# One core: the order of three neighbouring streams in a cross-attention and FFN kernel (output product, masks, NF4 dequantisation)

### What does this kernel compute?

```python
# x: (8, 128, 512); ctx: (8, 128, 512); 32 query heads, 8 kv heads, head size 128
def xattn(query, key, value, mask, Wq, Wk, Wv, Wo):
    q, k = rope(query @ Wq), rope(key @ Wk);  v = value @ Wv
    logits = 30 * tanh(q k^T * 0.0884 / 30)
    weights = softmax(where(mask, logits, -1e30))
    return (weights @ v).reshape(b, t, 4096) @ Wo
def nf4_quant_dequant(w):                  # blocks of 64 values
    absmax = max(abs(block));  n = block / absmax
    return NF4_CODE[searchsorted(bounds, n)] * absmax     # 15 bounds, 16 codes
def ffn(x, w1, w2, w3):
    dq1, dq2, dq3 = map(nf4_quant_dequant, (w1, w2, w3))
    return (silu(x @ dq1.T) * (x @ dq2.T)) @ dq3.T
x = x + xattn(layernorm(x), ctx, ctx, mask, Wq, Wk, Wv, Wo)
x = x + ffn(layernorm(x), w1, w2, w3)
```

### What does the change do?

It does five things. In each loop step the output product of step j-1 stands ahead of the transposes of step j, and VectorE adds that product to `y` and forms the low part of step j's rows after its NF4 adds. The ring of sign masks has five buffers for chunks 1 to 10, and ScalarE writes the masks of the next step. The NF4 adds follow one schedule over loop and FFN, two places a step or a little more, with other buffers for the last chunks. Between the V units and the loop, the first logits and the first mask product stand earlier, and the normalisation of chunk 1 later. In the start, the load of `x` and of the first NF4 chunk is issued by ScalarE's queue, and low parts 12 and 14 are formed by VectorE instead of GpSimd. The last masks and adds of the last chunk stand behind the first `w3` tile.

```diff
@@ schedule @@
-        FIRST_POOL = (0, 3, 6, 8, 10, 12, 14, 16, 18, 20, 22, 24, 26)
+        FIRST_POOL = (0, 3, 6, 8, 10, 16, 18, 20, 22, 24, 26)
-            return range(15 * v // 13, 15 * (v + 1) // 13) if v < 13 else range(0)
+            return range(15 * (v - 3) // 11, 15 * (v - 2) // 11) if 3 <= v < 14 else range(0)
+        def nf_before(slot):
+            if slot <= 56:
+                return max(0, slot - 2) * 116 // 54
+            if slot <= NSTEP:
+                return 116 + (0, 1, 2, 3, 4, 6, 8, 10, 12)[slot - 56]
+            return min(128 + 2 * (slot - NSTEP), 16 * 11)
+        def nf_adds(slot):
+            at = range(nf_before(slot), nf_before(slot + 1))
+            return [(1 + p // 16, p % 16 - p % 16 // 13) for p in at if p % 16 != 12]
+        def nf_signs(slot):
+            return [(c, i) for c, i in nf_adds(slot + 1) if c < 11] + [(c, i) for c, i in nf_adds(slot) if c == 11]
+        def nf_mask(c, i):
+            n = 15 * c + i
+            return nfq[:, n % 5, :] if 0 < c < 11 else nfp[:, n % 2, :]
@@ sync @@
-                if v == 14:
-                    nf_store(0)
...
+            nf_store(0)
@@ tensor @@
+                    if v == 15:
+                        logits(0)
                     q_unit(u)
...
+                    if j > 0:
+                        out_unit(j - 1)
                     pe.wait_ge(an_done, j + 1)
                     wait(pe, at_lo, j)
                     transpose4(trp, lambda g: nrm[:, b % 2, g * 128:(g + 1) * 128]).then_inc(at_done, 1)
-                    if j > 0:
-                        out_unit(j - 1)
@@ scalar @@
-                wait(act, nf_acc, n - 1)
-                nc.scalar.activation(nfp[:, n % 2, :], nf_bufs(c)[0][:, :], ACT.Sign, bias=bnd[:, i:i + 1])\
+                wait(act, nf_acc, n - 4 if 0 < c < 11 else n - 1)
+                nc.scalar.activation(nf_mask(c, i), nf_bufs(c)[0][:, :], ACT.Sign, bias=bnd[:, i:i + 1])\
...
+                if n == 9:
+                    act.dma_start(y[:, :, :], x_d.rearrange("b s d -> s b d")).then_inc(x_in, 16)
@@ vector, loop step @@
-                    if j > 1:
-                        add_out(j - 2)
                     dve.wait_ge(av_done, j + 1)
...
+                    adds = nf_adds(j)
+                    before = max(1, len(adds) - 1)
+                    for c, i in adds[:before]:
+                        nf_add(c, i)
...
+                    if j > 0:
+                        add_out(j - 1)
                     dve.wait_ge(at_hi, j + 1)
                     nc.vector.tensor_tensor(atl[:, j % 4, :], trp[:, :], as_f32(ath[:, j % 4, :]),
@@ vector and scalar, w3 tiles @@
+                if 1 <= n < 3:
+                    for c, i in nf_adds(NSTEP + 2 * HT + n - 1):
+                        nf_add(c, i)
@@ gpsimd @@
             for u in range(AHEAD):
+                if u == 5:
+                    mask(0)
                 query_rope(u)
...
                 if u == 3:
                     nf_rescale(0)
-            nf_normalise(1)
+            mask(1)
```

More of the change, by code:

```diff
@@ L103, in build @@
         qT = sb("qT", [128, 2, G, 512])
+        with ExitStack() as ffn:
+            nfw = sb("nfw", [128, CH], f32, ffn)
         wqh = sb("wqh", [128, G, KT, 128], f32r)
@@ L115, in build @@
         atl = sb("atl", [128, 4, 512], f32r)
+        with ExitStack() as loop:
+            nfq = sb("nfq", [128, 5, CH], u8, loop)
         vst = sb("vst", [128, 4, 512])
@@ L242, in nf_values, with nf_prepares, nf_finished @@
         def nf_values(v):
-            return range(15 * v // 13, 15 * (v + 1) // 13) if v < 13 else range(0)
+            return range(15 * (v - 3) // 11, 15 * (v - 2) // 11) if 3 <= v < 14 else range(0)
         def first_query(v):
             return {8: 0, 10: 1, 12: 2, 13: 3, 14: 4, 15: 5}.get(v)
[L250 to L258, removed]
+        def nf_before(slot):
[7 more added lines that the diff above has]
+            return [(1 + p // 16, p % 16 - p % 16 // 13) for p in at if p % 16 != 12]
+        def nf_prepares(slot):
+            return [c for c in range(2, 12) if nf_before(slot) <= 16 * c - 20 < nf_before(slot + 1)]
+        def nf_finished(slot):
+            return [c for c in range(1, 12) if nf_before(slot) < 16 * c <= nf_before(slot + 1)]
+        def nf_signs(slot):
[3 more added lines that the diff above has]
+            return nfq[:, n % 5, :] if 0 < c < 11 else nfp[:, n % 2, :]
         def wt_bank(n):
@@ L288, in nf_load @@
             def nf_load(c):
-                if c == 1 or c == NKV + 1:
-                    sp.wait_ge(nf_above, 15 * c)
-                elif c > 1:
+                if c == 1:
+                    sp.wait_ge(nf_above, 15)
+                else:
                     sp.wait_ge(nf_out, nf_stored(c - 2))
@@ L375, in head @@
                 last = kv == NKV - 1
[L376 to L413, removed]
+                for b in range(B):
+                    j = 8 * kv + b
+                    head_piece(j + 3)
+                    if b == 0 and kv > 0:
+                        wait(sp, av_done, j)
+                        sp.dma_start(vcur[:, 4:8, 0:DH], vs_d[kv, 1]).then_inc(v_in[1], 16)
+                    if b == 4 and not last:
+                        wait(sp, av_done, j)
+                        sp.dma_start(vcur[:, 0:4, 0:DH], vs_d[kv + 1, 0]).then_inc(v_in[0], 16)
+                    query_swap(j + AHEAD)
+                    if b in (1, 5) and not last:
+                        wait(sp, logits_done, j + 3)
+                        sp.dma_start(kcur[:, b // 4, :], ks_d[kv + 1, b // 4]).then_inc(k_in[b // 4], 16)
+                    for c in nf_finished(j - 2):
+                        nf_store(c)
+                    for c in nf_finished(j - 3):
+                        if c < NKV - 1:
+                            nf_load(c + 2)
+                    if j == 1:
+                        nf_load(2)
+                    if last and b == 2:
+                        sp.wait_ge(proj_done, NK + NUNIT)
+                        nf_load(NKV + 1)
+                    if last and b == 3:
+                        sp.wait_ge(nf_out, nf_stored(NKV - 1))
+                        for n in range(4):
+                            weights_in(n)
@@ L434, in _ @@
             for n in range(4, 2 * HT):
-                if n == 15:
+                if n == 16:
                     nf_store(NKV + 1)
-                if n == 17:
+                if n == 18:
                     nf_load(NKV + 3)
@@ L534, in _, with logits @@
                     first_transposes(u - 10)
+            def logits(j):
+                kv, h, s = j // B, j % B // 4, j % 4
+                if s == 0:
+                    pe.wait_ge(roped, NK + 8 * kv + 4 * h + 4)
+                    pe.wait_ge(k_in[h], 16 * kv + 16)
+                wait(pe, tanh_done, j)
+                nc.tensor.matmul(lgp[:, :], kcur[:, h, s * 128:(s + 1) * 128],
+                                 qT[:, h, :, s * 128:(s + 1) * 128], start=True, stop=True).then_inc(logits_done, 1)
             for v in range(16):
@@ L700, in nf_above_bound @@
                 n = 15 * c + i
-                wait(act, nf_acc, n - 1)
-                nc.scalar.activation(nfp[:, n % 2, :], nf_bufs(c)[0][:, :], ACT.Sign, bias=bnd[:, i:i + 1])\
+                if n == 15:
+                    for k in range(4):
+                        act.wait_ge(v_out[k], 64)
+                wait(act, nf_acc, n - 4 if 0 < c < 11 else n - 1)
+                nc.scalar.activation(nf_mask(c, i), nf_bufs(c)[0][:, :], ACT.Sign, bias=bnd[:, i:i + 1])\
                     .then_inc(nf_above, 1)
@@ L753, in _ @@
                     first_hi(n)
-                for i in nf_values(v):
+                for i in nf_values(v + 1):
                     nf_above_bound(0, i)
@@ L770, in head @@
                     j = 8 * kv + b
-                    bounds = nf_head(kv, b)
-                    for i in bounds[0:1]:
-                        nf_above_bound(kv + 1, i)
+                    signs = nf_signs(j)
+                    for c, i in signs[0:1]:
+                        nf_above_bound(c, i)
                     if not last:
@@ L777, in head @@
                         weights(j + 2)
+                    for c, i in signs[1:]:
+                        nf_above_bound(c, i)
                     act.wait_ge(at_done, j + 1)
@@ L837, in _ @@
                     hidden_hi(n - 1)
-                for c, i in nf_ffn(n):
-                    nf_above_bound(NKV + 1 + c, i)
+                for c, i in nf_signs(NSTEP + n):
+                    nf_above_bound(c, i)
             hidden_hi(2 * HT - 1)
-            for c, i in nf_ffn(2 * HT):
-                nf_above_bound(NKV + 1 + c, i)
             for n in range(HT):
@@ L848, in _ @@
                     act.wait_ge(gate_done, 2 * HT)
+                if 1 <= n < 3:
+                    for c, i in nf_signs(NSTEP + 2 * HT + n - 1):
+                        nf_above_bound(c, i)
```

(60 more changed lines are left out.)

14 lines of the change are left out of this document (5 added, 9 removed).

### What did one profiled run look like?

One profiled execution on the slowest core, in us unless ns is written; L12 is line 12 of the kernel. 1 busy time (PEld: TensorE's weight loads), 2 busy tenths in 40 slices (PEclk: granted clock), 3 DMA queues, 4 the chain that ended last, 5 costly groups with the idle time before them and its releaser, 6 DMA issues.

```text
span 914.8 us, 10681 instructions
## 1 busy us (share of the span) xinstructions
PE 818.3 (89%) x3806; PEld 650.5 (71%) x3806; DVE 669.7 (73%) x743; ACT 466.7 (51%) x571; POOL 446.3 (49%) x272
## 2 busy tenths in 40 slices
PE   6688893999999999999998998997779797994998
PEld 4576782677788777777886776775567686883886
DVE  3777752788888898888887987888766589698120
ACT  4014742565565656555655655655332576677100
POOL 1645056556857758659659568474102223253000
PEclk9899997999999999999999999999799999998999
DMA  9564735333433423435325234213013013120210
GB/s 328 151 188 140 209 92 169 90 81 93 144 92 90 126 79 114 123 81 155 81 70 167 58 92 144 57 48 101 1 32 133 24 35 114 32 76 23 84 58 35
DMA packets 63540, 91.75 MB, mean 100 GB/s; under 512 B 6784, under 2 KB 30464, under 8 KB 63488
## 3 DMA queue, kind: packets, MB, share of 16 engines
q1 hardware_dynamic: 63488, 91.07, 34.1%
HBM read 51.00 MB, written 19.07 MB: 77 GB/s over the span
## 4 chain that ended last, share of the span: by engine, by line
PE 51%; POOL 15%; DVE 13%; DMA 8%; issue 6%; ACT 5%; SPq 2%; POOLq 0%; DVEq 0%; ACTq 0%
POOL qT L1149 6%; PE bank L463 5%; PE bank L465 4%; PE bank L464 4%; DMA sw<-cs_loop 4%; PE bank L558 4%; PE bank L497 3%; PE bank L499 3%; PE bank L498 3%; PE bank L481 3%; PE bank L482 3%; PE bank L483 3%; PE avp L569 3%; DMA sw<-cs_start 3%; PE trp L470 2%
## 5 line engine op out<-in xcount | busy, mean ns | idle before, releaser
L1149 POOL TENSOR_TENSOR qT<-cs_loop,sw 128x512 f32<-128x512 f32 x58 | 92.6, 1597 | 104.9 <-DMA sw<-cs_loop 99.8
L763 ACT ACTIVATE eb<-bank 128x512 f32<-128x512 f32 x64 | 38.3, 598 | 194.4 <-PE bank L558 194.4
L890 DVE SCALAR_TENSOR_TENSOR nfa<-nfp,nfa 128x1408 f32<-128x1408 uint8 x56 | 106.8, 1907 | 32.5 <-ACT nfp L702 31.2
L890 DVE SCALAR_TENSOR_TENSOR nfv<-nfp,nfv 128x1408 f32<-128x1408 uint8 x56 | 106.5, 1902 | 28.0 <-ACT nfp L702 26.8
L1215 POOL TENSOR_TENSOR eb<-eb,maskf 128x512 f32<-128x512 f32 x64 | 91.1, 1425 | 62.4 <-ACT eb L765 62.4
L702 ACT ACTIVATE nfp<-nfv,bnd 128x1408 uint8<-128x1408 f32 x75 | 107.0, 1460 | 20.4 <-POOL nfv L1165 15.8
L497 PE MATMUL bank<-woh,ath 128*128 128x512 f32 x256 | 109.4, 427 | 0.0
L481 PE MATMUL bank<-xh,wqh 128*128 128x512 f32 x256 | 106.5, 416 | 0.0
L499 PE MATMUL bank<-woh,atl 128*128 128x512 f32 x256 | 103.2, 403 | 0.0
L498 PE MATMUL bank<-wol,ath 128*128 128x512 f32 x256 | 103.0, 402 | 0.0
L890 DVE SCALAR_TENSOR_TENSOR nfx<-nfp,nfx 128x1408 f32<-128x1408 uint8 x42 | 79.9, 1902 | 30.2 <-ACT nfp L702 30.2
(11 more groups left out here) (134 smaller groups left out, 1814.4 us busy)
## 6 DMA issues: line engine op xcount, KB each, us to landing
sw<-cs_loop SPq DMA_DIRECT2D x116, 128.0 KB, 2.3
stage<-wq_pieces SPq DMA_DIRECT2D x32, 256.0 KB, 2.9
stage<-wo_pieces SPq DMA_DIRECT2D x32, 256.0 KB, 2.9
stage<-dq_scratch SPq DMA_DIRECT2D x32, 256.0 KB, 3.2
sw<-cs_start SPq DMA_DIRECT2D x44, 128.0 KB, 2.4
ks_scratch<-qT SPq DMA_DIRECT2D x16, 256.0 KB, 2.3
vs_scratch<-vst SPq DMA_DIRECT2D x16, 256.0 KB, 3.3
kcur<-ks_scratch SPq DMA_DIRECT2D x16, 256.0 KB, 3.2
```

The source lines that it names most:

```text
L890: op = nc.vector.scalar_tensor_tensor(acc[:, :], nfp[:, n % 2, :], STEPS[i], acc[:, :], ALU.mult, ALU.add)
L1149: nc.gpsimd.tensor_tensor(dst, products(ru, slot)[:, 0, :], sw[:, slot, :], ALU.add).then_inc(roped, 1)
```

### How fast was the old version?

| what | value |
|---|---|
| median of the timed runs | 916.22 us |
| the profiled execution: its own time / its span | 916.73 us / 914.8 us |
| granted TensorE clock, mean | 0.962 |
| TensorE busy | 818.3 us (89%) |
| VectorE busy | 669.7 us (73%) |
| ScalarE busy | 466.7 us (51%) |
| GpSimd busy | 446.3 us (49%) |
| one NF4 add on VectorE (L890), mean | 1.90 us |
| one 128x512 mask product on GpSimd (L1215), mean | 1.43 us |
| one query rope sum on GpSimd (L1149), mean | 1.60 us |

### What happened to the run time?

The edit saved 2.9% of the run time.

The kernel after the change takes 888.34 us (median of 4 runs, 886.28 to 891.12) beside 915.12 us for the kernel before in the same runs: a ratio of 0.9714, 95% interval 0.967 to 0.9758. The profiled execution took 886.28 us, its span is 884.5 us (914.8 before), and the mean granted clock rose from 0.962 to 0.977.

The account below looks back on a forecast made before the run. The prediction took TensorE to bound the kernel, so only its standing time could be won: 916.2 - 12 - 4 - 8 - 2 + 2 - 5 = 887 us, 8 times in 10 between 874 and 904.

Parts of the forecast that it names:

- The first mask product, 12 us off: Ahead of step 0: TensorE's 13.6 us standstill until GpSimd's first mask product mostly goes, 12 us off.
- The transposes' wait for normalised rows, 4 us off in the loop and 8 in the last head: Loop and last head: output product's twelve matmuls cover nearly all of the transposes' 17.9 us wait; 4 and 8 us off.
- VectorE's longer step as the strongest way to a loss: Loop: VectorE waits for each output product, 0.4 us in each of 56 steps, about 926 us; slower overall given 0.09.
- 2 us off for the rope sums: Logits' wait of 12.5 us for the query rope mostly stays; 2 us off.
- 2 us on for the heavier VectorE: Loop: two adds a step instead of 1.875 cost VectorE 0.24 us a step; with later low parts, 2 us added.
- The w3 wait, 5 us off: First down product: TensorE's 11.7 us wait for the low part of w3, now ahead of the last adds; 5 us off.

### Why the prediction of the time was right, and which of its steps were not

The forecast was 887 us and the kernel took 888.3. That the total came so near is luck, as large errors cancel. By the profiles, what lies ahead of step 0 became 22.3 us shorter (12 forecast), the last head 14.3 (8 forecast) and the FFN 11.0 (5 forecast, and in another place), while steps 0 to 56 became 17.3 us longer where 4 were to be gained.

**Main cause of the gain.** Handing over earlier from the V units to step 0 gives most: with this part alone (first logits and first mask product earlier, normalisation of chunk 1 and store of chunk 0 later) the kernel took 903.2 us, 0.9818 of before, some 17 us (11 to 23 by the interval). The rest comes from a pair. With the output product ahead of the transposes alone the kernel took 952.8 us (1.0373); with the new NF4 stream alone (five mask buffers, masks written one step ahead, one schedule of adds) 927.5 us (1.0102); with everything but the new order 911.0 us (0.9921). Together they belong to 888.3 us (0.9714), so the order, harmful alone, is worth 19 us beside the stream. If the hand-over (0.9818) and the start (0.9963) multiply, 0.7% is left for the pair, about as much as the interval of the hand-over alone is wide to each side; the pair was not run by itself.

**The first mask product, 12 us off.** The forecast took 12 us off because the first logits and the first mask product come earlier and the store of chunk 0 later. It was right in mechanism, a little small: TensorE's wait of 13.6 us for it fell to under 1 us, and in the profiles the stretch from the first query unit to step 0 fell from 52.4 to 38.2 us.

**The transposes' wait for normalised rows, 4 us off in the loop and 8 in the last head.** It did go, from 17.9 to 3.2 us, and the last head fell from 73.6 to 59.3 us. But in steps 0 to 56 of the kernel before it was only 1.9 us, so 4 could not be won there; 16.0 us of it lay in the last head, where a new wait of 4.5 us for a low part of the gate weights took some of the gain back. What the forecast did not see is what makes this possible. With the order alone, each step is closed into a circle: ScalarE's mask behind the copy of the rows, VectorE's add of it, the sum into `y`, the low part, the output product, the next transposes, 8.4 us round where a step has 7.7 us of matmuls. Putting that one mask ahead of the copy brought 952.8 down to 920.4 us. In the change the masks are written one step ahead into the ring of five, so a mask behind the copy is no longer the one that VectorE adds next: with the later masks of a step put back behind the copy there, the circle did not return (882.6 us). The forecast named VectorE's longer step as the strongest way to a loss, at 926 us if it came; it is real, but its cause is the mask on ScalarE, and the stream defuses it.

**The loop: 2 us off for the rope sums, 2 us on for the heavier VectorE.** This is the step that failed. Steps 0 to 56 became 17.3 us longer (450.1 to 467.3), with the same 438 us of matmul work. The forecast took 2 us off the logits' wait for rope sums and priced the two adds a step as time of VectorE. VectorE had room: between 160 and 600 us its adds, without the first of each chunk, stood 62.4 us for masks before and at most 0.4 us after. The wait for rope sums grew, in this stretch from 9.8 to 17.4 us, and waits of 8.9 us ahead of the output products are new. The largest losses sit at changes of chunk: steps 9 and 32 take 13.8 and 14.1 us, in the kernel before 8.0 and 7.7. GpSimd normalised the new chunk only behind a rope sum that waits for a DMA; the chunk's first mask stood in ScalarE's queue ahead of the copy of the rows; and the output product, now ahead of the transposes, waited with them. With only the normalisation moved ahead of that rope sum the kernel took 875.4 us (0.9556), and the stretch 454.5 us, 12.8 less, with 2.4 us of waits ahead of output products instead of 8.9. The remaining 4.4 us are as much as its waits for rope sums (14.2 us) exceed those of the kernel before (9.8). Why these come later is open; GpSimd's longer products are a candidate that no run took away. The same swap in the kernel before was not run either. There the normalisation stood behind the rope sum too, but TensorE had no wait ahead of the output product. The PSUM page of the Trainium skill ("PSUM — Partial Sum Buffer", section "Engine vs sequencer instructions") calls the queue of ScalarE strictly first in, first out. The trace agrees: the copy had its input at about 209 us and began at 216.65, right behind the mask that had waited 7.88 us.

**The w3 wait, 5 us off.** The wait fell by 1.8 us only, from 11.7 to 9.9, as the adds now stand between the tiles and TensorE waits twice, 5.7 and 4.2 us. What was won ahead of the first down product (6.1 us) is paid back behind it (5.9). But the FFN as a whole is 11.0 us shorter (232.5 to 221.5), and with the stream alone it was as short (221.7): of two waits in the gate and up products, one is gone and the other fell to 1.1 us. In the kernel before they were 5.0 us for a piece of the gate and up weights from memory and 4.9 us for a low part of these weights:

```profile
PE bank L470 <- DMA stage<-dq_scratch: 5.0, 1, 5.0
PE trp L470 <- DVE wgl L1072: 4.9, 1, 4.9
```

The forecast did not name them. Which part of the stream removes them was not separated.

**The start, nothing counted.** The first query unit began 8.1 us earlier in the profile. The start alone measured 0.9963 with an interval of 0.9922 to 1.0004, and its first query unit began at 102.0 us; with the hand-over alone, which also moves the adds of chunk 0, it began at 101.4, with neither between 103.8 and 106.2. So both have a share, and a part is spread between executions.

### What carries over to other kernels?

Before an item is moved in one engine's order, follow its input back through every in-order queue to the same item of the step before: if the way closes, its length is the new step, whatever the busy shares say (here a mask of 1.46 us on ScalarE decided between 920 and 953 us). In a queue, place what waits for a DMA behind what does not, above all where a new chunk begins: one swap of two lines on GpSimd was worth another 14 us (run only in the kernel after the change). And two parts that belong together may each cost time alone, so undo them from the full change as well as adding them to the old kernel.

### What did the runs show of the hardware?

VectorE and GpSimd slow each other. With the denser stream the mean mask product on GpSimd, between 160 and 600 us, went from 1.42 to 1.89 us, though its shape is the same; the mean rope sum fell from 1.60 to 1.48 us, so not every product meets more of it. Rows of GpSimd in the kernel after, the same normalising or rescaling of 128x1408 twice, and of VectorE around them:

```profile
397.65 3.94 POOL L1183 TENSOR_TENSOR nfa<-nfa,nfr 128x1408 f32<-128x1408 f32 x1
407.37 2.55 POOL L1183 TENSOR_TENSOR nfx<-nfx,nfm 128x1408 f32<-128x1408 f32 x1
397.14 2.04 DVE L908 SCALAR_TENSOR_TENSOR nfx<-nfq,nfx 128x1408 f32<-128x1408 uint8 x1
408.05 2.62 DVE L905 TENSOR_SCALAR nfv<-nfq 128x1408 f32<-128x1408 uint8 x1
221.34 0.88 DVE L905 TENSOR_SCALAR nfv<-nfq 128x1408 f32<-128x1408 uint8 x1
```

The first GpSimd product begins while the add of 397.14 runs and ends 2.4 us behind its end (399.18 to 401.59), as if it had started there; the second takes 2.55 us, and now it is VectorE's 0.88 us operation that lasts 2.62 us and ends 0.75 us behind GpSimd's (409.92 to 410.67). The SBUF page of the Trainium skill ("SBUF — State Buffer", section "Who interferes with whom") states an exclusive lock on a shared pair of ports: the one that starts first keeps it, the other stands until it is done. The trace agrees in both directions, with these ends. The add of 397.14 itself took 2.04 us, where that of 394.47, with GpSimd idle, took 1.61: a rope sum of GpSimd ran beside its start until 397.69.

Standing time on TensorE is also paid a second time: behind the 4.25 us stall of step 9 the matmuls follow each other at 0.43 us until 221.93 us and at 0.23 us from there, the two levels of 1.2 and 2.4 GHz. The granted clock was 1.00 ahead of the stall, 0.56 from 218.05 to 221.93 and 1.00 behind; nine matmuls took 3.9 us there instead of 2.1.
